# A graph layer kernel: one first product in the dense step, and the step's work dealt anew over the engines

## The edit

TensorE makes the first product once per dense step, into two alternating banks, and the version with gamma folded in is gone. Its sum of squares is taken by ScalarE (Square with an accumulated output) in place of bn_stats on VectorE; that works because the weights and bias are centred, so that the mean is zero. VectorE multiplies by the inverse deviation and gamma with four instructions, one per tile, in place of one over four tiles, and it now also scales the second-layer product into the output (one instruction, which were four on ScalarE) and makes the fourth x1 tile, which GpSimd made. The edge tile is scaled by its edge weights before the transpose, by GpSimd; its bias and beta are now added by small bf16 products on TensorE; its statistics come from a Square on ScalarE. Steps lag differently (gamma and scaling two steps behind, beta and residual three, running maximum four), each engine's order within the step is new, the gathers of source rows drop the bounds check, and twelve steps rather than eight precede the loop.

```diff
@@ GpSimd, per step
-                if pool_shares(s, 4):
-                    pool.tensor_scalar(x1[:, b, CH - 1, :], hn[:, (s - 4) % SLOTS, CH - 1, :], ...)
-                if is_tile(s, 1):
-                    pool.tensor_tensor(q, q, vec_raw[:, BET_P, :], ALU.add).then_inc(S["pool_p"], 1)
-                if is_dense(s, 1):
-                    pool.wait_ge(S["dve_t"], s)
+                if is_dense(s, 3):
+                    pool.wait_ge(S["dve_t"], s - 2)
...
+            def scale_src(t):
+                slot = t % SLOTS
+                pool.wait_ge(src_in[slot], 16 * (t // SLOTS + 1))
+                r = rows[:, slot, SRC, :]
+                pool.tensor_tensor(r, r, e_scale[:, t:t + 1].broadcast_to([P, D]), ALU.mult).then_inc(S["scaled"], 1)
...
+                if is_tile(s, -1) and s > 0:
+                    scale_src(s + 1)
@@ TensorE, per step: x1 transposes and second-layer product now come first
-                    dense_products(HD, 0, W_TOP, 0).then_inc(S["pe_b"], 1)
...
-                    dense_products(HG, 1, W_GAM, 0).then_inc(S["pe_bg"], 1)
...
+                if is_group(c, 1):
+                    pe.wait_ge(S["act_a"], s)
+                    need(pe, S["dve_t"], s - 2)
+                    pe.matmul(H[1 - b], ones3[:, :], bias3[:, :], start=True, stop=False, skip_group_check=True)
+                    for m in range(CH):
+                        last = pe.matmul(H[1 - b][:, cols(m, m + 1)], xT[:, 1 - b, m, :], w_cen[:, W_TOP, :],
+                                         start=False, stop=is_dense(c, 1), skip_group_check=True)
...
+                    pe.matmul(PT, edge_beta3[:, :], ones3[:, :], start=True, stop=False, skip_group_check=True)
+                    pe.matmul(PT, pooled[:, 1 - b, :], ident[:, :], start=False, stop=True, skip_group_check=True) \
+                        .then_inc(S["pe_cp"], 1)
+                if is_tile(c, 1):
+                    pe.matmul(HE, ones3[:, :], pool_bias3[:, :], start=True, stop=False, skip_group_check=True)
+                    pe.matmul(HE, xT[:, 1 - b, SRC, :], w_cen[:, W_POOL, :],
+                              start=False, stop=True, skip_group_check=True).then_inc(S["pe_e"], 1)
@@ ScalarE, per step: x1T, Sqrt, squares of Y, x1, squares of H, square of HE, xT
+                def squared(bank, kind):
+                    for m in range(CH):
+                        last = nc.scalar.activation(junk[:, kind * CH + m, :], bank[:, cols(m, m + 1)], ACT.Square,
+                                                    accum_out=squares[:, b, kind * CH + m:kind * CH + m + 1])
+                    return last
...
-                    for m in range(CH):
-                        last = nc.scalar.activation(outb[:, b, m, :], Y[1 - b][:, cols(m, m + 1)], ACT.Copy,
-                                                    scale=st[:, 7, ROOT + m:ROOT + m + 1])
...
+                if is_group(c, 1):
+                    act.wait_ge(S["pe_b"], s)
+                    squared(H[1 - b], 0).then_inc(S["act_h"], 1)
@@ VectorE, per step
-                        last = own.mark(dve.bn_stats(bn[:, m, :], bank[:, cols(m, m + 1)])) if m < CH - 1 \
-                            else dve.bn_stats(bn[:, m, :], bank[:, cols(m, m + 1)]).then_inc(S["dve_h"], 1)
...
-                        last = dve.tensor_tensor(
-                            hn[:, (c - 1) % SLOTS, :, :], HG.rearrange("p (c d) -> p c d", c=CH),
-                            st[:, 7, 0:CH].unsqueeze(2).broadcast_to([P, CH, D]), ALU.mult)
...
+                    own.mark(dve.scalar_tensor_tensor(st[:, 5, TOP:EDG + 1], squares[:, 1 - b, :], 1.0 / D,
+                                                      eps[:, 0:1].broadcast_to([P, EDG + 1 - TOP]), ALU.mult, ALU.add))
...
+                    for m in range(CH):
+                        last = dve.scalar_tensor_tensor(hn[:, (c - 2) % SLOTS, m, :], H[b][:, cols(m, m + 1)],
+                                                        st[:, 7, TOP + m:TOP + m + 1], vec_raw[:, GAM_F, :],
+                                                        ALU.mult, ALU.mult)
...
+                if is_dense(c, 7):
...
+                    dve.tensor_tensor(outb[:, b, :, :], Y[1 - b].rearrange("p (c d) -> p c d", c=CH),
+                                      st[:, 7, ROOT:ROOT + CH].unsqueeze(2).broadcast_to([P, CH, D]), ALU.mult) \
+                        .then_inc(S["dve_o"], 1)
...
+                    for m in range(X1_ACT, CH):
+                        last = dve.scalar_tensor_tensor(x1[:, b, m, :], hn[:, (c - 4) % SLOTS, m, :],
+                                                        st[:, 7, RES + m:RES + m + 1],
+                                                        st[:, 3, TOP + m:TOP + m + 1].broadcast_to([P, D]),
+                                                        ALU.mult, ALU.add)
...
+                    last.then_inc(S["dve_x"], 1)
```

More of the change, by code:

```diff
@@ L172, in gnn_kernel @@
         outb = sb("outb", [P, 2, CH, D])
-        junk = sb("junk", [P, 2, CH, D], BF16)
-        bn = sb("bn", [P, 2 * CH + 1, 6])
+        junk = sb("junk", [P, 2 * CH + 1, D], BF16)
+        eps = sb("eps", [P, 1])
+        bn = sb("bn", [P, CH, 6])
         st = sb("st", [P, 8, 3 * CH + 1])
-        ysq = sb("ysq", [P, 2, CH])
+        squares = sb("squares", [P, 2, 2 * CH + 1])
         agg_all = sb("agg_all", [P, EDGE * CH, D])
@@ L289, in step @@
                 b = c % 2
-                if is_group(c, -1) and c + 1 < DENSE - 1 and c != 1:
-                    need(sp, S["dve_v"], s - 2)
+                if is_group(c, -1) and c + 1 < SLOTS and c != 1:
                     load(i, c + 1)
@@ L310, in step @@
                         sp.wait_ge(dst_stored[j], 16 * (len(range(j, TILES, SLOTS)) - (c + 1 == DENSE)))
-                if is_group(c, -1) and c + 1 >= DENSE - 1:
-                    need(sp, S["dve_v"], s - 2)
+                if is_group(c, -1) and c + 1 >= SLOTS:
+                    sp.wait_ge(S["dve_v"], s - 2)
                     load(i, c + 1)
@@ L360, in by, with gather @@
                 return bass.IndirectOffsetOnAxis(ap=columns[:, t:t + 1].bitcast(U32), axis=0)
+            def gather(rows_of, table, columns, t):
+                return pool.indirect_dma_start(rows_of, None, table, by(columns, t))
             def gather_src(t):
                 slot = t % SLOTS
-                indirect(rows[:, slot, SRC, :], None, x[:, :], by(src_i, t)).then_inc(src_in[slot], 16)
+                gather(rows[:, slot, SRC, :], x[:, :], src_i, t).then_inc(src_in[slot], 16)
             def gather_dst(t):
@@ L368, in gather_dst @@
                 indirect(x_dst[:, slot, :], None, x[:, :], by(dst_i, t)).then_inc(dst_in[slot], 16)
-            for t in range(2):
+            def scale_src(t):
[3 more added lines that the diff above has]
+                pool.tensor_tensor(r, r, e_scale[:, t:t + 1].broadcast_to([P, D]), ALU.mult).then_inc(S["scaled"], 1)
+            for t in range(3):
                 gather_src(t)
+            pool.wait_ge(S["e_ready"], 1)
+            scale_src(1)
+            for t in range(3):
                 gather_dst(t)
@@ L426, in gather_x1 @@
                 for n in range(PAIR):
-                    indirect(rows[:, slot, n, :], None, x1_table[:, :], by(src_i, q * PAIR + n)) \
+                    gather(rows[:, slot, n, :], x1_table[:, :], src_i, q * PAIR + n) \
                         .then_inc(x1_in[slot], 16)
@@ L480, in step @@
[L480 to L488, removed]
@@ L489, in step @@
-                if is_dense(c, 1):
-                    need(pe, S["dve_t"], s - 1)
-                    dense_products(HG, 1, W_GAM, 0).then_inc(S["pe_bg"], 1)
[L492 to L499, removed]
@@ L511, in step @@
                     pe.wait_ge(S["act_c"], s - 5)
-                    need(pe, S["act_o"], s - 7)
+                    if is_dense(c, 8):
+                        pe.wait_ge(S["dve_o"], s - 7)
+                    elif c >= 8:
+                        pe.wait_ge(S["act_o"], s - 7 - DENSE)
                     for m in range(CH):
-                        last = pe.matmul(Y[b][:, cols(m, m + 1)], x1T[:, 1 - b, m, :], w_cen[:, W_ROOT, :],
+                        last = pe.matmul(Y[b][:, cols(m, m + 1)], x1T[:, b, m, :], w_cen[:, W_ROOT, :],
@@ L515, in step @@
                                          start=True, stop=True, skip_group_check=True)
                     last.then_inc(S["pe_d"], 1)
+                if is_group(c, 0):
+                    need(pe, S["act_a"], s)
+                    pe.wait_ge(rows_in[slot], 16 * since(i, c + SLOTS, slot, SLOTS))
+                    if is_tile(c, 0):
+                        pe.wait_ge(*((S["first_scaled"], 1) if c == 0 else (S["scaled"], s)))
+                    for m in range(CH + 1 if is_tile(c, 0) else CH):
+                        last = pe.transpose(XT[:, cols(m, m + 1)], rows[:, slot, m, :], ident[:, :])
+                    last.then_inc(S["pe_a"], 1)
@@ new lines, in step @@
+                if c == 1:
```

(192 more changed lines are left out.)

181 lines of the change are left out of this document (38 added, 143 removed).

## The computation

```python
def layer0(x, src, dst, w):                      # 50000 x 128 nodes, 12500 edges sorted by dst
    e = x[src] * (1.0 + softplus(coeff_raw) * w[:, None])
    pooled = relu(layer_norm(e @ pool_w + pool_b, ln_pool_g, ln_pool_b))
    aggregate = maximum(segment_max(pooled, dst, num_segments=N), 0.0)
    h = concatenate([x, aggregate], axis=-1) @ final_w + final_b
    return relu(layer_norm(h, ln_final_g, ln_final_b))

x = layernorm(x + layer0(x, src, dst, edge_weight))
# relational layer: per edge, basis coefficients of its type; mean over the edges of a node
aggs = [segment_sum(x[src] * comp[edge_type][:, b:b + 1], dst) / maximum(deg, 1) for b in range(8)]
x = layernorm(x + concatenate(aggs + [x], axis=1) @ weight.reshape(-1, 128) + bias)
```

## Where the time went without the edit

| | |
|---|---|
| median of 3 runs | 1096.82 us (1089.39 to 1106.78) |
| profiled execution, its own time | 1102.65 us |
| its span | 1100.9 us |
| TensorE busy in the span | 953.1 us (87%) |
| VectorE busy | 836.1 us (76%) |
| ScalarE busy | 613.1 us (56%) |
| GpSimd busy | 766.9 us (70%) |
| mean granted TensorE clock | 0.927 |

### One profiled run, no edit

One profiled execution on the slowest core, in us unless ns is written; L12 is line 12 of the kernel. 1 busy time (PEld: TensorE's weight loads), 2 busy tenths in 40 slices (PEclk: granted clock), 3 DMA queues, 4 the chain that ended last, 5 costly groups with the idle time before them and its releaser, 6 DMA issues. The chain is left out here.

```text
span 1100.9 us, 24831 instructions
## 1 busy us (share of the span) xinstructions
PE 953.1 (87%) x6322; PEld 783.0 (71%) x6322; DVE 836.1 (76%) x3370; ACT 613.1 (56%) x2194; POOL 766.9 (70%) x798
## 2 busy tenths in 40 slices
PE   5899999999999999999987676746988889898983
PEld 4678888888888888888876565635777667676762
DVE  6989999989999999999886565652666666666763
ACT  2278888888888888888896454551112111121111
POOL 5688888888888888888736455466455556556643
PEclk9699999999999999999998788776989989999987
DMA  6245656565555656656542112111011101111110
GB/s 196 75 151 184 190 188 198 181 193 188 186 188 188 188 188 190 189 184 197 178 134 87 53 59 74 50 39 44 16 30 34 37 30 38 39 36 36 42 33 22
DMA packets 80164, 125.38 MB, mean 114 GB/s; under 512 B 15661, under 2 KB 31239, under 8 KB 79990
## 3 DMA queue, kind: packets, MB, share of 16 engines
q1 hardware_dynamic: 62838, 94.59, 25.8%
q0 software_dynamic: 15744, 29.71, 10.4%
q10 hardware_dynamic: 1536, 0.56, 0.2%
HBM read 56.85 MB, written 70.48 MB: 116 GB/s over the span
## 5 line engine op out<-in xcount | busy, mean ns | idle before, releaser
L462 PE MATMUL ps<-w_cen,xT 128*128 128x128 f32 x1768 | 282.7, 298 | 0.0
L462 PEld LDWEIGHTS ps<-w_cen,xT 128*128 128x128 f32 x1768 | 232.8, 200 | 52.6 <-issue 52.6
L558 PE MATMUL ps<-work,w_cen 128*128 128x256 f32 x784 | 205.1, 420 | 2.6 <-issue 2.6
L558 PEld LDWEIGHTS ps<-work,w_cen 128*128 128x128 f32 x784 | 161.1, 211 | 34.3 <-issue 6.0
L357 POOL DMA_INDIRECT out_rows<-outb,scat_i x98 | 98.6, 1006 | 110.8 <-ACT outb L695 87.0
L654 ACT ACTIVATE work<-work,st 128x128 f32<-128x128 f32 x394 | 163.9, 485 | 1.8 <-DMA x_table<-work,scat_i 1.6
L685 ACT COPY xT<-ps 128x256 f32<-128x256 f32 x49 | 18.2, 372 | 253.8 <-remote 128.5
L357 POOL DMA_INDIRECT x_table<-work,scat_i x98 | 98.8, 1008 | 83.3 <-ACT work L654 56.8
L1014 DVE TENSOR_TENSOR work<-ps,xT 128x1024 f32<-128x1024 f32 x98 | 118.8, 1213 | 40.6 <-PE ps L573 22.4
L514 PE MATMUL ps<-w_cen,work 128*128 128x128 f32 x984 | 139.4, 285 | 6.8 <-ACT outb L669 3.0
L902 DVE BATCH_NORM_STATS2 bn<-ps 128x6 f32<-128x128 f32 x369 | 85.1, 285 | 78.5 <-remote 38.2
(11 more groups left out here) (139 smaller groups left out, 1737.1 us busy)
## 6 DMA issues: line engine op xcount, KB each, us to landing
rows<-in_x SPq DMA_DIRECT2D x97, 256.0 KB
x_table<-work SPq DMA_DIRECT2D x97, 256.0 KB
out_rows<-outb SPq DMA_DIRECT2D x97, 256.0 KB
x_dst_table<-x_dst SPq DMA_DIRECT2D x98, 64.0 KB
rows<-x_dst_table SPq DMA_DIRECT2D x24, 256.0 KB
y_root<-in_type_line SPq DMA_DIRECT2D x12, 192.0 KB
rows<-in_x,src_i POOLq DMA_INDIRECT x98
x_dst<-in_x,dst_i POOLq DMA_INDIRECT x98
```

The lines of the kernel that those rows point to most:

```text
L462: last = pe.matmul(bank[:, cols(m, m + 1)], xT[:, 1 - b, m, :], w_cen[:, w, :], start=False, stop=not edge, skip_group_check=True)
L558: last = pe.matmul(MT[b][:, 0:PAIR * D], w_cen[:, W_BASE + m, :], prod[:, b, m, :, :].rearrange("p t d -> p (t d)"), start=(m == 0), stop= ...
```

## On the chip

Run time went up by 3.7%.

The changed kernel takes 1137.18 us (median of its runs, 1129.88 to 1150.4) against 1095.95 us for the kernel before on the same chip: ratio 1.037, 95% interval 1.0332 to 1.0407. It is slower by about 41 us, where 31 us less were forecast. The profiled execution took 1145.63 us with a span of 1143.8 us.

What follows compares the result with a forecast made beforehand. TensorE was taken to bound the dense steps at 5.33 us; once relieved, VectorE and ScalarE near 4.75 plus waits of 0.2 to 0.3 make 5.0, so 0.32 x 98 = 31 us less: 1066 us, from 1032 to 1097.

Steps and rivals of the forecast that it cites:

- the sum: Dense steps: busy time per engine after the change, plus waits, gives 5.0 us per step, 31 us less over 98 steps.
- VectorE's load: Dense steps: VectorE, busy 4.87 us before, loses bn_stats, gains output scaling and an x1 tile: about 4.7 us.
- The waits of 0.2 to 0.3 us per step: Dense steps: waits expected from two engines near 4.75 us and a chain through VectorE, TensorE and ScalarE.
- ScalarE's load: Dense steps: ScalarE, busy 4.60 us, gives away output scaling (1.16) and gains squares (1.05 and 0.27): 4.76 us.
- TensorE's load: Dense steps: half the first products go (1.16 us), bias and small products taken as cancelling: about 4.15 us.
- The strongest way to the other side: Dense steps: TensorE with gaps gets less clock, 4.15 becomes 5.0, steps 5.6 us, 1123 us; slower by over 2%: 0.09.
- Edge groups and pair steps unchanged: Outside the dense steps: edge groups and pair steps taken as unchanged within a few microseconds.

## Review

### Why the prediction was wrong

The prediction counted busy time per dense step, found that TensorE would be relieved, and expected the 98 steps to go from 5.33 to 5.0 us, 31 us less. The kernel became 41 us slower. Two steps of it failed: a cost that was in no term of the sum (1), and the load of VectorE (2).

1. **The main cause: VectorE's loop came to lie where each pass has to fetch instructions again.** This was in no term of the sum. At each of the nine back-edges of its dense loop (the jumps from the end of a pass to the start of the next) VectorE stood still for 3.6 to 4.9 us, 40.3 us in all, for nothing that the profile shows. Instructions were fetched at that time: the instruction queue moved 78 packets instead of 28, and packets began at 366.80 and 370.48 us around the pause from 367.40 to 372.25 us. The dense stage grew by 46.4 us: its last group of rows was copied at 589.75 us instead of 543.35. The pauses are most of that; after each of them TensorE also ran at 1.2 GHz for a stretch. With 64 empty instructions put before that loop, and nothing else changed, the pauses vanished, the queue moved 33 packets, and the kernel took 1082.01 us against 1083.91 for the kernel before: the ratio went from 1.037 to 0.998. The reverse holds too: 88 empty instructions before VectorE's loop in the kernel before made it 6% slower (1152.29 us), with 79 packets. In the built programs VectorE's dense loop is instructions 228 to 525 before the change and 320 to 606 after it. The body is shorter than before, 286 instead of 297; what moved it is the longer setup and the twelve steps instead of eight ahead of the loop. The loop starts at 228 and 384 were good, those at 316 and 320 bad, and each of the two bodies had a good place and a bad one, so the longer or shorter body does not explain the pauses; whether a much shorter one would be free of them, no run shows. The Trainium skill, "Runtime: NRT & Kernel Launch", section "Instruction fetch mechanics", says that instructions come in pages of 16 KiB (256 instructions), that most engines hold two, and that a taken branch to outside them forces a fetch before execution goes on. The runs agree in this: a body of 286 to 297 instructions is longer than one such page and can lie on two or on three, and in the bad place the queue moved 45 packets more over nine back-edges (78 and 33) and 51 more over ten (79 and 28), about five for each. Where the page borders lie in these programs was not measured, so that a loop on three pages is what makes a place bad is inferred.

2. **VectorE's load: 4.7 us forecast, 5.10 measured.** This is the second failed step, and it alone would have made the forecast miss. With the loop moved, VectorE is busy 191.22 of 200 us between 300 and 500 us and a step takes 5.33 us as before: the change gains nothing (ratio 0.998, interval 0.9947 to 1.0014). The waits of 0.2 to 0.3 us per step that the sum put on top of the load came out, at (200 - 191.22)/37.5 = 0.23 us; what is too small is the load. The sum priced the fourth x1 tile at 0.28 us by an instruction of the same shape from the edge groups, where GpSimd has no arithmetic at that time. In the dense steps it takes 0.60 us, since it falls into GpSimd's addition of beta and ends only after it (in one step at 401.12 and 400.96 us, and 0.15 us after it in all 83 steps between 100 and 540 us). After the dense steps of the same kernel it takes 0.34 to 0.35. That is up to 0.32 of the missing 0.4 us; the rest was not traced to a row. With the loop moved and that tile given back to GpSimd the steps fell to 5.09 us and the kernel to 1062.89 us (0.9792 of before, interval 0.9742 to 0.9842), though the wait for GpSimd only went over to the next instruction: a 128x4 operation took 715 ns on average instead of 152. So the gain that was forecast can be had in part, but not by this deal of the work. The Trainium skill, "SBUF — State Buffer", section "SBUF: two separate sides", says that VectorE and GpSimd share a pair of SBUF ports as an exclusive lock, that a VectorE operation with two SBUF inputs needs it against a GpSimd operation that reads SBUF, and that the loser waits for the whole instruction. The trace agrees: the 128x4 operation with two SBUF inputs took 0.84 us in place of 0.15 and ended with GpSimd's instruction, and the 128x512 scaling with its source in PSUM took its usual 0.68 us inside it.

3. **ScalarE's load: right.** 4.76 us were forecast; with the loop moved it is 180.87/37.5 = 4.82.

4. **TensorE's load: 4.15 us forecast, 177.90/37.5 = 4.74 measured.** It did fall from 5.3, but the small products do not cancel against the bias product that went, as was assumed: the bias rows fell by 0.38 us per step, while the two new bf16 products take 225 ns each and the pooled tile's product has two passes where the transpose had one (0.48 us where it was 0.32). By these rows about 0.2 of the missing 0.6 us is there; the rest was not taken apart. It decided nothing, as VectorE is above it.

5. **The strongest way to the other side, less clock for a TensorE with gaps: it gave nearly the right size (steps of 5.6 us, 1123 us) by the wrong cause.** The mean granted clock between 300 and 500 us did fall from 1.00 to 0.93. But with the pauses gone it was 1.00 again, with TensorE busy for only 177.90 of 200 us. The lower level (1.2 GHz) came once after each of the nine pauses, not with the lighter load; it is a result of them.

6. **Edge groups and pair steps unchanged: right.** From the last dense group's copy to the end of the program it took 557.5 us before and 554.0 after, and the pair product of VectorE has a mean of 1213 ns in both.

### What to carry to other kernels

A sum of busy times says nothing of where an engine's loop lies in its program: when a change lengthens what comes before a loop, compare the packets of the instruction queues and look at the first instruction of the loop body for idle time put down to "issue", once per pass. If it is there, move the loop with a few empty instructions before judging the rest of the change; here that alone was worth about 42 us. And price an instruction of VectorE from a stage in which GpSimd does what it will do beside it, because time in which it is held by GpSimd is shown as its own busy time and moves to the next instruction when this one is taken away.

### What the runs showed of the hardware that was not expected

- The place of VectorE's loop in its program is worth 3.9% in one kernel and 6% in the other: 1.037 and 0.998, 1.00 and 1.06, by 64 and 88 instructions that do nothing.
- A loop in a bad place can pause twice per pass: in the kernel before with its loop moved, 22.9 us in ten pauses before the first instruction and 15.9 us in ten a few instructions later.
- GpSimd is held by VectorE too: in the kernel before, its x1 tile had a mean of 955 ns and in all 83 steps between 100 and 540 us ended 0.24 to 0.32 us after VectorE's addition of the rows, which has two SBUF inputs; at the end of GpSimd's step, away from that addition, the same operation and shape took 442 ns.
- The granted clock of the dense stage stayed at 1.00 with TensorE busy for 177.90 of 200 us. With pauses of up to 4.9 us of VectorE every 47.7 us its mean was 0.93: 1.2 GHz for a stretch after each pause, 2.4 GHz between them.
